# Order of VectorE's small operations in a Householder reduction: the reciprocal behind the root, and three copies ahead of the row of y

## What was changed

In `vector_v` the wait for the root and the reciprocal move ahead of the product for `unit_half`, the scalar behind the reciprocal moves ahead of the product for `a_masked`, and three copies (v into V, the negated off-diagonal into e, the unit column into xe) move from `vector_w`, where they stood between the scalar `sc[13]` and the wait for it, to `vector_v`, between the reciprocal `sc[8]` and its half `sc[9]`. The copy into xe now counts on the chain's semaphore.

```diff
@@ -3046,13 +3046,14 @@
             behind(self.w_row_made)
             self.update_by_w(dve, s, tiles, mark)
         behind(c_half)
-        mark(v.tensor_scalar(col(self.uh), self.xe[:, ts, 1:2], sc[:, 3:4], None, ALU.mult))
+        dve.wait_ge(s["hh_root"], n + 1)
+        c_inv = mark(v.reciprocal(sc[:, 4:5], sc[:, 2:3]))
+        c_uh = mark(v.tensor_scalar(col(self.uh), self.xe[:, ts, 1:2], sc[:, 3:4], None, ALU.mult))
+        behind(c_inv)
+        c_two = mark(v.scalar_tensor_tensor(out=sc[:, 5:6], in0=sc[:, 0:1], scalar=sc[:, 4:5], in1=sc[:, 2:3],
+                                            op0=ALU.mult, op1=ALU.add))
         mark(v.tensor_tensor(col(self.am), at(self.A, 1), at(self.after, 1), ALU.mult))
-        dve.wait_ge(s["hh_root"], n + 1)
-        behind(mark(v.reciprocal(sc[:, 4:5], sc[:, 2:3])))
-
-        behind(mark(v.scalar_tensor_tensor(out=sc[:, 5:6], in0=sc[:, 0:1], scalar=sc[:, 4:5], in1=sc[:, 2:3],
-                                           op0=ALU.mult, op1=ALU.add)))
+        behind(c_two)
         v.scalar_tensor_tensor(out=self.vb[:, ts], in0=self.uh[:, ts], scalar=sc[:, 5:6], in1=self.xe[:, ts, 0],
                                op0=ALU.mult, op1=ALU.add).then_inc(s["hh_v_ready"], 1)
         c_g = mark(v.tensor_tensor(sc[:, 6:7], sc[:, 5:6], sc[:, 3:4], ALU.mult))
@@ -3065,8 +3066,10 @@
         mark(v.reciprocal(self.tau[:, bass.ds(k, 1)], sc[:, 7:8]))
         c_tau = mark(v.reciprocal(sc[:, 8:9], sc[:, 7:8]))
         behind(c_tau)
-        c_end = mark(v.tensor_scalar(sc[:, 9:10], sc[:, 8:9], 0.5, None, ALU.mult))
-        behind(c_end)
+        mark(v.tensor_scalar(self.V[:, ts, bass.ds(k, 1)], col(self.vb), 1.0, None, ALU.mult))
+        mark(v.tensor_scalar(self.e[:, bass.ds(k, 1)], sc[:, 6:7], -1.0, None, ALU.mult))
+        mark(v.tensor_copy(self.xe[:, ts, 1:2], at(self.upto, 1)))
+        behind(mark(v.tensor_scalar(sc[:, 9:10], sc[:, 8:9], 0.5, None, ALU.mult)))
 
     def vector_w(self, dve, s, n, k, tiles, mark):
 
@@ -3091,9 +3094,6 @@
                                            in1=at(self.after, 1), op0=ALU.mult, op1=ALU.mult))
         behind(c_vy)
         c_k = mark(v.tensor_scalar(sc[:, 13:14], sc[:, 10:11], sc[:, 8:9], sc[:, 9:10], ALU.mult, ALU.mult))
-        mark(v.tensor_scalar(self.V[:, ts, bass.ds(k, 1)], col(self.vb), 1.0, None, ALU.mult))
-        mark(v.tensor_scalar(self.e[:, bass.ds(k, 1)], sc[:, 6:7], -1.0, None, ALU.mult))
-        v.tensor_copy(self.xe[:, ts, 1:2], at(self.upto, 1))
         behind(c_k)
         dve.wait_ge(s["hh_y_row_read"], n + 1)
         less_p = lambda out, x, p: mark(v.scalar_tensor_tensor(out=out, in0=x, scalar=sc[:, 13:14], in1=p,
```

## The program it belongs to

```python
def _L2_ffn_ref(x, Wg, bg, W1, b1, W2, b2):
    ...
    for e in range(E):                      # E = 8 experts, x is 8192 x 128, W1[e] 128 x 512
        h = jax.nn.gelu(xf @ W1[e] + b1[e], approximate=False)
        out = out + w_dense[:, e:e + 1] * (h @ W2[e] + b2[e])

def _L3_gnn_ref(features, A, W1, b1, W2, b2):
    B, N, D_IN, HID, D_OUT = (64, 512, 128, 128, 128)
    ...
    L_norm = d_inv_sqrt[:, None] * L * d_inv_sqrt[None, :]
    _, U = jnp.linalg.eigh(L_norm)          # here 256 x 256
    agg = jnp.einsum('mn,bnd->bmd', U.T, features)
    ...
```

## Baseline

| | before |
|---|---|
| median of 3 runs | 5830.82 us (5827.23 to 5833.89) |
| profiled execution, its own time | 5827.95 us |
| its span | 5826.1 us |
| mean granted TensorE clock | 0.882 |
| PE busy | 4259.3 us (73%) |
| DVE busy | 3912.2 us (67%) |
| ACT busy | 1856.0 us (32%) |
| POOL busy | 720.5 us (12%) |
| stretch 2680 to 3360 us: PE, DVE busy, clock | 585.95, 544.51 us, 0.92 |
| stretch 3400 to 3870 us: PE, DVE busy, clock | 401.71, 392.92 us, 0.93 |

### Profiler output for the unedited kernel

How to read it: one execution, slowest core, us unless ns; L and a number is a source line. 1 busy time by engine, 2 the same in 40 slices (tenths; PEclk the granted TensorE clock), 3 DMA queues, 4 the chain that set the end, 5 groups by cost and what they waited for, 6 DMA issues and landing times. The chain is left out here.

```text
span 5826.1 us, 86145 instructions
## 1 busy us (share of the span) xinstructions
PE 4259.3 (73%) x25938; PEld 3244.5 (56%) x25938; DVE 3912.2 (67%) x18572; ACT 1856.0 (32%) x4781; POOL 720.5 (12%) x955
## 2 busy tenths in 40 slices
PE   6958888875997899888888888888860010675775
PEld 5746666653665788766666675656540010454564
DVE  6946666633786445487878788878879999344223
ACT  4634444322664455422222223323320000121232
POOL 1001111010000000011111110001010000146332
PEclk9979999988998999899989999999985555898998
DMA  1010000000000000000000000000000000001456
GB/s 35 1 33 1 1 1 1 1 2 9 1 1 25 22 1 1 1 1 1 1 1 1 1 1 1 1 1 1 1 1 0 0 1 0 1 28 45 152 166 190
DMA packets 84826, 107.57 MB, mean 18 GB/s; under 512 B 13064, under 2 KB 64912, under 8 KB 84368
## 3 DMA queue, kind: packets, MB, share of 16 engines
q1 hardware_dynamic: 75152, 82.89, 4.8%
q0 software_dynamic: 9216, 19.19, 0.9%
HBM read 78.68 MB, written 23.37 MB: 18 GB/s over the span
## 5 line engine op out<-in xcount | busy, mean ns | idle before, releaser
L2074 PE MATMUL PS<-xnT,l2f_w 128*128 128x512 f32 x1024 | 553.0, 666 | 0.0
L2079 PE MATMUL PS<-l2f_w,l2f_hT 128*128 128x128 f32 x4096 | 541.8, 289 | 7.0 <-DVE l2f_acc L2230 7.0
L2148 ACT ACTIVATE l2f_hT<-PS,l2f_b 128x512 f32<-128x512 f32 x512 | 351.3, 686 | 576.3 <-PE PS L2074 555.3
L2079 PEld LDWEIGHTS PS<-l2f_w,l2f_hT 128*128 128x128 f32 x4096 | 502.6, 201 | 7.5 <-issue 7.5
L3029 POOL TENSOR_TENSOR hh_scalars<-hh_scalars,hh_half 128x1 f32<-128x1 f32 x256 | 169.5, 662 | 1473.3 <-DVE hh_scalars L3040 1473.3
L1782 PE MATMUL PS<-l2g_hT,l2g_wih 128*128 128x128 f32 (+3 forms) x1152 | 304.6, 416 | 11.7 <-DVE l2g_hT L1918 11.7
L2074 PEld LDWEIGHTS PS<-xnT,l2f_w 128*128 128x128 f32 x1024 | 190.1, 207 | 138.2 <-issue 138.2
L1782 PEld LDWEIGHTS PS<-l2g_hT,l2g_wih 128*128 128x128 f32 x1152 | 220.0, 198 | 62.4 <-DVE l2g_hT L1918 19.8
L1838 ACT ACTIVATE l2g_gates<-PS,l2g_bias 128x128 f32<-128x128 f32 (+3 forms) x576 | 202.1, 424 | 157.6 <-PE PS L1788 120.3
L3003 PEld LDWEIGHTS PS<-ident,hh_v 128*128 128x128 f32 x768 | 114.0, 201 | 215.3 <-DVE hh_v L3056 202.9
L3003 PE MATMUL PS<-ident,hh_v 128*128 128x128 f32 x768 | 150.8, 308 | 98.0 <-DVE hh_v L3056 97.1
(11 more groups left out here) (689 smaller groups left out, 10790.0 us busy)
## 6 DMA issues: line engine op xcount, KB each, us to landing
l3f_pk<-L_ffn_pack_dram SPq DMA_DIRECT2D x71, 580.0 KB, 3.9
l3f_xs<-routed_rows SPq DMA_DIRECT2D x71, 132.0 KB, 2.2
l3f_yb<-routed_y SPq DMA_DIRECT2D x32, 256.0 KB, 4.4
l2f_w<-L_ffn_W_dram SPq DMA_DIRECT2D x16, 256.0 KB
out_dram<-x_resident SPq DMA_DIRECT2D x16, 256.0 KB, 4.4
l0f_inw<-L_ffn_hy_in_w_T_dram SPq DMA_DIRECT2D x1, 2336.0 KB, 8.4
routed_y<-l3f_y,l3f_slot POOLq DMA_INDIRECT x142, 3.5
routed_rows<-l3f_rows,l3f_at POOLq DMA_INDIRECT x128, 2.3
```

Source lines behind the costliest of these rows:

```text
L2074: nc.tensor.matmul(PS[:, 2 + k, :], w1[:, e, k * PT:(k + 1) * PT], core.xnT[:, :], start=True, stop=True).then_inc(s["h_psum"], 1)
L2079: last = nc.tensor.matmul(PS[:, e_bank(e), t * PT:(t + 1) * PT], hT[:, e % 2, k, t * PT:(t + 1) * PT], w2[:, e, k, :], start=(k == 0), sto ...
L2148: nc.scalar.activation(hT[:, e % 2, k, :], PS[:, 2 + k, :], ACT.Gelu, bias=b1[:, e, k:k + 1]).then_inc(s["gelu_done"], 1)
```

## A guess before measuring

VectorE was taken to bound the 256 reflectors. 29 us from the two-tile half and nothing from the one-tile half, less about a third, gave 20 us gained: 5811 us, between 5799 and 5826.

## Measured

Run time went up by 0.99%.

The changed kernel takes 5889.39 us (median of 4 runs, 5883.7 to 5892.16) against 5831.93 us before in the same comparison (4 runs, 5827.23 to 5833.89): ratio 1.0099, 95% interval 1.0084 to 1.0113. That is 57 us lost where 20 were to be won.

What follows compares the result with a forecast made beforehand.

Steps and rivals of the forecast that it cites:

- 20 were to be won: Whole kernel: about a third of the summed gain is lost to step ends and low-clock TensorE stretches, leaving 20 us.
- they fill its wait and add about 0.08: Three copies behind the second reciprocal: at about 0.06 us each they fill its 0.14 us wait, adding about 0.08.
- The 0.92 us wait for the row of y: Even reflectors: this VectorE wait absorbs the copies' added 0.08 us; in odd ones it counts in full.
- which were to win 0.19 us: Odd reflectors of the two-tile first half: net gain of 0.19 us each; even ones 0.27.
- where 29 us were to be won: First 128 reflectors, two tiles: 64 pairs of even and odd reflectors at 0.46 us give 29 us.
- where nothing was to change: Last 128 reflectors, one tile: 3 us won by the copies less 3 lost by the reciprocal, so nothing.
- The reciprocal.: Reciprocal directly behind the root: gains about 0.19 us with two tiles, perhaps loses 0.02 with one.
- VectorE's instruction order bounds the reduction: Reflector stretch, 2444 to 4325 us: VectorE issues nearly without a break; TensorE's work mostly ends inside its work.
- The copies' departure from behind the scalar sc[13]: L3093 to L3099: removing three copies wins only about 0.08 us in the first half, 0.06 in the second.
- The way to a slower kernel that was named: Late root, reciprocal delays products 0.02 us 256 times, copies cost 0.08 in 128 odd reflectors: 5846 us; slower: chance 0.05.

## Afterwards

### Why the prediction was wrong

**The main cause.** The kernel lost 57 us mainly since three small copies, two of them to addresses that depend on the loop's counter and one from such an address, were put where nothing covers them. Moving the copies alone made the kernel 1.12% slower (interval 0.89 to 1.35%), the whole change 0.99% (0.84 to 1.13%). In the traces the reduction went from 1876.8 us to 1920.5 with the copies alone moved and to 1932.0 with the whole change: the copies make 44 of its 55 us, and the reciprocal's move the other 11. From the second reciprocal to VectorE's next large operation 0.37 us became 0.74. Three operations of the same shapes with fixed addresses in the same place made that 0.55: half of the price is the operations, the other half the register instruction that stands ahead of each copy and that the views of the profile leave out.

**The step that failed: "they fill its wait and add about 0.08".** The forecast let the copies run while the reciprocal's result was on its way. The diff keeps the wait as an unchanged line ahead of them, so they run behind it, and they add 0.37 us. Their price of 0.06 us was read where they stood before, behind the scalar sc[13] of 0.27 us. There the trace has the register instructions of the second and third copy 0.31 and 0.27 us ahead of the start of the operation in front of their copy, done while VectorE was busy with others. In the new place each starts only when the operation before its copy has started, takes 0.04 us, and the copies start 0.11 us apart. Copies put ahead of the wait still cost 0.16 us, and copies behind the reciprocal's half 0.26, not 0.08.

The Trainium skill's page "Perfetto Trace Analysis", section "Per-engine timelines", says that a VectorE instruction waits for its semaphores in a queue of its own while the sequencer, which hands the engine its instructions, goes on to the next, and that an instruction which the sequencer handles alone waits in the sequencer. The second agrees with the trace: with the wait on the first copy's register instruction, that copy starts 0.27 us behind the reciprocal, and with it on an engine instruction 0.18. By the first the addresses should have been ready once the half carried the wait, and the copies have followed at 0.06. They followed at 0.10 to 0.11, and the first register instruction started 0.015 us behind the start of the half, not during its wait: the measurement decides.

**The 0.92 us wait for the row of y was read from one kind of reflector.** With two tiles it did take the copies: it fell to 0.54, and even reflectors went from 7.05 to 6.88 us. The sum let it take them with one tile too. There VectorE was idle for only 0.14 us before it read the row: an even one-tile reflector went from 4.88 to 5.14 us, and an odd one from 5.82 to 6.23. Odd two-tile reflectors, which were to win 0.19 us, went from 7.05 to 7.25, a little more than the even ones won. The two-tile half of the reduction therefore came out even (1055.8 and 1056.2 us), where 29 us were to be won, and the one-tile half lost 55 (821.0 and 875.9), where nothing was to change. Of these 55, the 4th to the 15th reflector of the eight steps have 32, the first three of each step 14 and the last 9.

**The reciprocal.** Its direction was right with two tiles, and the size off: v is written 0.10 us earlier, not 0.19. With one tile it is written 0.10 us later, not 0.02. The reciprocal now needs both VectorE's own update and the root. The compiled program puts the root's wait on a semaphore instruction of its own, and the trace has that one 0.04 us behind the root's end, 0.05 long, and the reciprocal 0.04 behind it: 0.13 us instead of 0.04. In the kernel before with only the product for `a_masked` put behind the next scalar, the product for `unit_half` stays ahead of the reciprocal and takes one of the two waits. Then v came at 1.26 us again with one tile and at 1.69 with two, against 1.76, and the kernel took 0.12% less than before (interval 0.02 to 0.22%). The reciprocal's move alone gave a ratio of 1.0025 (1.001 to 1.0041); in its trace the reduction won 24.9 us with two tiles and lost 23.2 with one.

**What was right.** VectorE's instruction order bounds the reduction: its periods moved with what stood in its queue. The copies' departure from behind the scalar sc[13] gave back 0.08 us with two tiles and 0.06 with one, as forecast. The way to a slower kernel that was named, a late root and copies that count in odd reflectors, has both parts of what happened, but it put 5846 us where 5889 were measured: it left out the even one-tile reflectors, priced the copies at 0.08, and had 0.02 us for the reciprocal's delay, where 0.10 were measured.

**A false lead.** The view of waits showed 55 us more for GpSimd's root, just the length that the reduction lost. With the copies alone moved that wait was 15.5 us as before, and 44 of the 55 us were lost; with the reciprocal alone moved it was 70.3 us, and the reduction was 1.7 us shorter than before. That wait stands for the most part for products that used to run in it and now run behind.

**Outside the reduction.** The kernel with only the reciprocal moved is 12 us slower though its traced reduction is not. Its profiled execution loses 18 us in one stretch of layer 3, some 640 us behind the last reflector, where TensorE has the lower clock level for 85 us instead of 27 (mean granted clock 0.78 against 0.91, the same matmuls). The changed kernel loses 9 us there, at 0.84. That time goes to TensorE's lower clock, not to VectorE's queue; whether the changed order brings the lower clock about, no run shows.

**Left open.** Why the clock stays low for longer in that stretch: TensorE was busy for 46 to 49 us of the 640 us ahead of it in each of these kernels. And why the first and last reflectors of each step lose more than those between.

### What to carry to other kernels

Before small operations are moved into an engine's wait, look on which side of the wait they land, and whether they have register instructions for computed addresses: take their price from a place where nothing hides them, and look for them in the compiled list, as a view of the profile may leave them out. Read the idle time they are to fill in every kind of iteration, not in one. And leave an instruction that needs two engines' results with one wait, by letting a useful operation in front of it take the other. When the total and the changed stage disagree, compare the granted clock of the other stages.

### What the runs showed of the hardware that was not expected

A small VectorE operation on one element per partition followed the one ahead of it after 0.06 to 0.07 us, but after 0.10 to 0.11 us when a register instruction stood between them that had not run ahead. That instruction itself took 0.04 us. Behind the half of the reciprocal, which waited, the next register instruction started 0.015 us after the half's start, not during its wait.

The reciprocal behind GpSimd's root started 0.11 to 0.13 us behind the root's end where it had two semaphore waits, and 0.03 to 0.04 us behind it where it had one and nothing else held it up. The difference is a semaphore instruction of 0.05 us, which takes the second wait.
